# Feed-forward bias copied into the PSUM banks by ScalarE, and list and count products that read runs

**Profile.** One profiled execution on the slowest core, in us unless ns is written; L12 is line 12 of the kernel. 1 busy time (PEld: TensorE's weight loads), 2 busy tenths in 40 slices (PEclk: granted clock), 3 DMA queues, 4 the chain that ended last, 5 costly groups with the idle time before them and its releaser, 6 DMA issues. The chain is left out here.

```text
span 737.0 us, 11142 instructions
## 1 busy us (share of the span) xinstructions
PE 677.6 (92%) x3683; PEld 515.8 (70%) x3683; DVE 600.2 (81%) x1442; ACT 486.1 (66%) x1017; POOL 401.2 (54%) x360
## 2 busy tenths in 40 slices
PE   4999999999799989999999999999999999986840
PEld 3776687777577767777787777777778777764620
DVE  6667586799489769998988999889899899799781
ACT  3333133857467766886697677769766778588793
POOL 8220075467465646764854867575547714766413
PEclk9997999999899999999999999999999999999975
DMA  7920033653373447346544735743665352554542
GB/s 230 238 66 15 1 92 92 142 127 108 116 150 92 153 122 154 106 140 123 146 136 132 157 112 167 118 137 128 152 144 153 112 101 86 154 112 129 127 100 83
DMA packets 39695, 91.20 MB, mean 124 GB/s; under 512 B 10419, under 2 KB 11718, under 8 KB 39638
## 3 DMA queue, kind: packets, MB, share of 16 engines
q0 software_dynamic: 31392, 82.48, 43.5%
q1 hardware_dynamic: 8246, 8.02, 3.9%
HBM read 49.97 MB, written 20.99 MB: 96 GB/s over the span
## 5 line engine op out<-in xcount | busy, mean ns | idle before, releaser
L516 ACT ACTIVATE squares<-rows,nmean 125x512 bf16<-125x512 f32 x200 | 142.2, 713 | 30.3 <-DVE nmean L858 11.8
L436 POOL DMA_DIRECT2D x_rows<-be_all x40 | 51.2, 1469 | 70.1 <-ACT rows L534 41.7
L910 PE MATMUL pP<-wo_hi,aT_hi 128*125 128x512 f32 x160 | 68.3, 427 | 3.0 <-DVE aT_lo L816 3.0
L383 POOL DMA_INDIRECT out_dram<-rows,node_idx x40 | 45.8, 1145 | 45.7 <-ACT rows L560 37.3
L379 POOL DMA_INDIRECT xd<-in_x_dram,dst_idx x40 | 51.3, 1282 | 32.9 <-PE pT L970 21.6
L560 ACT ACTIVATE rows<-rows,shift,rs 125x512 f32<-125x512 f32 x80 | 60.4, 806 | 13.0 <-DVE shift L883 10.9
L910 PE MATMUL pP<-xTs_hi,wv_hi 128*128 128x500 f32 x160 | 67.7, 423 | 0.0
L910 PE MATMUL pP<-xTd_hi,wq_hi 128*128 128x500 f32 x160 | 64.9, 406 | 0.0
L910 PE MATMUL pP<-xTs_hi,wk_hi 128*128 128x500 f32 x160 | 64.4, 402 | 0.0
L910 PE MATMUL pP<-wo_lo,aT_hi 128*125 128x512 f32 x160 | 64.1, 401 | 0.3 <-issue 0.3
L910 PE MATMUL pP<-wo_hi,aT_lo 128*125 128x512 f32 x160 | 63.9, 399 | 0.3 <-issue 0.3
(11 more groups left out here) (183 smaller groups left out, 1809.9 us busy)
## 6 DMA issues: line engine op xcount, KB each, us to landing
x_rows<-be_all POOLq DMA_DIRECT2D x40, 512.0 KB
dst_row<-in_dst_dram SPq DMA_DIRECT2D x9, 250.5 KB
q<-in_L_gnn_Wq_dram SPq DMA_DIRECT2D x1, 1024.0 KB, 5.7
rows<-in_L_gnn_Wk_dram SPq DMA_DIRECT2D x1, 1024.0 KB
rows<-in_L_gnn_Wv_dram SPq DMA_DIRECT2D x1, 1024.0 KB, 6.4
x_rows<-in_L_gnn_Wo_dram SPq DMA_DIRECT2D x8, 128.0 KB
xd<-in_x_dram,dst_idx POOLq DMA_INDIRECT x40
xs<-in_x_dram,src_idx POOLq DMA_INDIRECT x40
```

The lines of the kernel that those rows point to most:

```text
L383: pool.indirect_dma_start(out, bass.IndirectOffsetOnAxis(ap=table[:, column:column + 1].bitcast(U32), axis=0), rows, None, bounds_check=N ...
L436: pool.dma_start(xr_wide[n], be2_all[:, :].rearrange("p (a d) -> p a d", a=1).broadcast_to([P, 2, D]), accum_op=ALU.add).then_inc(s[f"be_a ...
L516: ins = act.activation(squares[:, t, :], w[n][:, t, :], ACT.Square, bias=nmean[c][n][:, t:t + 1], accum_out=sq[c][n][:, t:t + 1])
L910: ins = pe.matmul(acc, left(a, k), right(b, k), start=(k == 0 and a == b), stop=(k == KC - 1 and a == 1))
```

**Starting point.**

| | us |
|---|---|
| time, median of 3 executions (lowest, highest) | 736.78 (735.37, 739.01) |
| the profiled execution's own time | 738.67 |
| its span in the profile | 737.0 |
| TensorE busy / weight loads | 677.6 (92%) / 515.8 (70%) |
| VectorE busy | 600.2 (81%) |
| ScalarE busy | 486.1 (66%) |
| GpSimd busy | 401.2 (54%) |
| mean granted TensorE clock | 0.961 of full speed |

**Reference program.**

```python
q = (h @ Wq).reshape(n, H, DK); k = (h @ Wk).reshape(n, H, DK); v = (h @ Wv).reshape(n, H, DK)
e = jnp.einsum('ehd,ehd->eh', k[src], q[dst]) / np.sqrt(DK)
m = jax.ops.segment_max(e, dst, num_segments=n)
ex = jnp.exp(e - m[dst])
z = jax.ops.segment_sum(ex, dst, num_segments=n)
a = jax.ops.segment_sum((ex / z[dst])[:, :, None] * v[src], dst, num_segments=n)
x = _layernorm(h + a.reshape(n, DM) @ Wo, ln1_g, ln1_b)
f = jax.nn.relu(x @ W1 + b1) @ W2 + b2
return _layernorm(x + f, ln2_g, ln2_b)        # then, outside: _layernorm(h + this)
```

**Patch.**

- The bias b2 + be1 becomes a float32 tile on all partitions (`bias_all`, made by two loads, the second adding). For each job ScalarE writes zeros over `pF[0][:, 0:125]` and the bias into `pF[1]` (step `seed`), and after the ReLU the bias into `pF[0]`. F1 and F2 then add to what the banks hold (`start=False`), and the two bias products of each job, with the preparation of the bias in three parts, are gone. One product per bank (`BITS`) is run once ahead of them.
- The count and list products read one-hot tiles stored so that the columns of one product are adjacent (before, 8 elements apart). VectorE's build of the high one-hots now reads the digit with a stride of 0 innermost.
- The softmax sums are turned by a product with 8 columns (one for each head) in place of a 128-column turn.
- In the last round the final normalisation of N0, E0 and E1 runs on VectorE (`z9`) in place of ScalarE (`z`).
- The load that adds be2 reads it from DRAM in place of a tile.
- All numbers in `PLAN` are new, so the order of the steps of every engine differs. The plan itself, 150 lines of numbers, is left out below.

```diff
         hots = x_all[:, 0:4, :].rearrange("p a b -> p (a b)").bitcast(BF16)
         hot_low = [hots[:, P * T8 * b:P * T8 * (b + 1)].rearrange("p (n t) -> p n t", t=T8) for b in range(2)]
-        hot_high = [hots[:, 2 * P * T8 + NL * T8 * b:2 * P * T8 + NL * T8 * (b + 1)].rearrange("p (n t) -> p n t", t=T8) for b in range(2)]
+        hot_high = [hots[:, 2 * P * T8 + NL * T8 * b:2 * P * T8 + NL * T8 * (b + 1)].rearrange("p (t n) -> p t n", t=T8) for b in range(2)]
         values = [w_all[:, 0:3, :].rearrange("p a b -> p (a b)").bitcast(BF16)[:, 2 * NL * T8 * b:2 * NL * T8 * (b + 1)]
-                  .rearrange("p (v n t) -> p v n t", v=2, t=T8) for b in range(2)]
+                  .rearrange("p (v t n) -> p v t n", v=2, t=T8) for b in range(2)]
...
         row_total, row_off = small[:, 880:881].bitcast(BF16)[:, 0:1], small[:, 882:883]
         bits = w_all[:, 6, :].bitcast(BF16)
-        low_b, high_b, column_b = (bits[:, 80 * n:80 * n + 80] for n in range(3))
+        low_b, high_b = (bits[:, 80 * n:80 * n + 80] for n in range(2))
+        column_b = hots[:, 2 * (P + NL) * T8:2 * (P + NL) * T8 + NL]
         dst_low_i, dst_high_i = (att[0:R, 0, CT * n:CT * n + CT].bitcast(I32) for n in range(2))
         dst_low_b, dst_high_b, repeat_total = (att[:, 0, 100 + CT * n:140 + CT * n].bitcast(BF16)[:, 0:CT] for n in range(3))
...
-            for tile, vec in ((g1_all, g1), (be2_all, be2), (g2_all, g2)):
+            for tile, vec in ((g1_all, g1), (g2_all, g2)):
                 sp.dma_start(tile[:, :], to_all(vec, D)).then_inc(s["all_loaded"], 16)
+            sp.dma_start(bias_all[:, :], to_all(b2, D)).then_inc(s["b2_loaded"], 16)
             wo_rows = Wo.rearrange("(h m d) n -> h d m n", h=HEADS, m=KC)
             for h in range(HEADS):
                 sp.dma_start(stage["o"][HD * h:HD * h + HD, :, :], wo_rows[h]).then_inc(s["wo_loaded"], 16)
-            on.wait_ge("bias_zero", 1)
-            on.wait_ge("bias_steps", 6)
-            with nc.allow_non_contiguous_dma("short columns, once"):
-                sp.dma_start(bias_dram.rearrange("a (k p) -> p a k", p=P), bias_parts[:, :, :]).then_inc(s["bias_kept"], 16)
...
                       allow_small_or_imprecise_dtypes=True).then_inc(s["iota_done"], 1)
+            pool.iota(column_b, pattern=[[1, NL]], base=0, channel_multiplier=0,
+                      allow_small_or_imprecise_dtypes=True).then_inc(s["iota_done"], 1)
             pool.iota(part_col[:, :], pattern=[[0, 1]], base=0, channel_multiplier=1,
                       allow_small_or_imprecise_dtypes=True).then_inc(s["iota_done"], 1)
             pool.memset(eps_col[:, :], EPS).then_inc(s["init_done"], 1)
...
+                elif step == "BIAS":
+                    on.wait_ge("b2_loaded", 16)
+                    pool.dma_start(bias_all[:, :], to_all(be1, D), accum_op=ALU.add).then_inc(s["bias_loaded"], 16)
                 elif step == "SAVE":
                     on.wait_ge("fill_ready", 1)
                     pool.dma_start(fill_dram.rearrange("(t e) a -> t (e a)", e=R), fill_nodes).then_inc(s["fill_written"], 16)
@@ -428,15 +423,17 @@
                     slot, what = step.split(".")
                     n = SLOTS.index(slot)
                     if what == "be":
...
                         if slot[0] == "N":
                             on.wait_ge("n1_done", nth("act.norm", slot, i))
                         else:
                             on.wait_ge("hx_done", 4 * i + 2 * (n - 2) + 2)
-                        pool.dma_start(xr_wide[n], be2_all[:, :].rearrange("p (a d) -> p a d", a=1).broadcast_to([P, 2, D]),
+                        pool.dma_start(xr_wide[n], bass.AP(tensor=be2.tensor, offset=be2.offset, ap=[[0, P], [0, 2], [1, D]]),
                                        accum_op=ALU.add).then_inc(s[f"be_added_{slot}"], 16)
                     elif what == "out":
-                        on.wait_ge("rows_done", nth("act.z", slot, i))
+                        if ("dve.z9", slot, i) in steps_done:
+                            on.wait_ge("last_rows_done", nth("dve.z9", slot, i))
+                        else:
+                            on.wait_ge("rows_done", nth("act.z", slot, i))
                         for t in range(2):
                             scatter(w_wide[n][:, t, :], node_idx if slot[0] == "N" else edge_idx, 4 * i + 2 * (n % 2) + t, f"out_{slot}")
             for slot in SLOTS:
...
@@ -550,6 +547,16 @@
                         on.wait_ge("b1_done", 1)
                         on.wait_ge("h_filled", nth("pe.F1", slot, i))
                         act.activation(hT[:, :], pF[0][:, 0:R], ACT.Relu, bias=b1_col[:, :]).then_inc(s["h_done"], 1)
+                        on.wait_ge("h_done", nth("act.F1", slot, i))
+                        act.activation(pF[0][0:R, :], bias_all[0:R, :], ACT.Copy).then_inc(s["seeded_1"], 1)
+                    elif what == "seed":
+                        on.wait_ge("bits_set", 1)
+                        on.wait_ge("bias_loaded", 16)
+                        before = job_before(i, slot)
+                        if before:
+                            on.wait_ge("x2_done", 2 * nth("dve.x2", before[1], before[0]))
+                        act.activation(pF[0][:, 0:R], ident[:, 0:R], ACT.Copy, scale=0.0).then_inc(s["cleared"], 1)
+                        act.activation(pF[1][0:R, :], bias_all[0:R, :], ACT.Copy).then_inc(s["seeded_0"], 1)
                     elif what == "sq":
                         squares_of(2)
                     elif what == "sq3":
...
+
+            def one_hot_high(dest, parts, digits, name):
+                dve.tensor_tensor(dest[0:parts, :, :], column_b[0:parts, :].rearrange("p (a n) -> p a n", a=1).broadcast_to([parts, T8, NL]),
+                                  digits.rearrange("p (t a) -> p t a", a=1).broadcast_to([parts, T8, NL]), ALU.is_equal)\
+                    .then_inc(s[name], 1)
 
             def one_hot(dest, parts, width, digits, name):
                 dve.tensor_tensor(dest[0:parts, 0:width, :], iota_b[0:parts, 0:width, :],
...
                     one_hot(hot_low[b], P, P, low_b[:, T8 * c:T8 * c + T8], "hot2")
-                    one_hot(hot_high[b], P, NL, high_b[:, T8 * c:T8 * c + T8], "hot2")
+                    one_hot_high(hot_high[b], P, high_b[:, T8 * c:T8 * c + T8], "hot2")
                     on.wait_ge("hot2", 2 * c + 2)
                     dve.tensor_tensor(values[b][:, 1], hot_high[b], column_b[:, T8 * c:T8 * c + T8]
-                                      .rearrange("p (a t) -> p a t", a=1).broadcast_to([P, NL, T8]), ALU.mult).then_inc(s["column_set"], 1)
+                                      .rearrange("p (t a) -> p t a", a=1).broadcast_to([P, T8, NL]), ALU.mult).then_inc(s["column_set"], 1)
                 elif step == "LIST":
...
-                        .then_inc(s["rz_done"], 1)
+                    dve.reciprocal(rz[:, :, :].rearrange("p t h -> p (t h)"), pS[0:R, 0:4 * HEADS]).then_inc(s["rz_done"], 1)
                     on.wait_ge("rz_done", i + 1)
                     on.wait_ge("rzb_done", i)
...
+                    elif what == "z9":
+                        on.wait_ge("shifted", nth("dve.r3", slot, i))
+                        for t in range(2):
+                            ins = dve.tensor_scalar(w[n][:, t, :], w[n][:, t, :], rs[3][n][:, t:t + 1], shift[n][:, t:t + 1],
+                                                    ALU.mult, ALU.add)
+                        ins.then_inc(s["last_rows_done"], 1)
                     elif what == "r3":
...
                     on.wait_ge("hot", 2 * c + 2)
                     for t in range(T8):
-                        ins = pe.matmul(pS[:, 0:NL], hot_low[c % 2][0:R, :, t], hot_high[c % 2][0:R, :, t],
+                        ins = pe.matmul(pS[:, 0:NL], hot_low[c % 2][0:R, :, t], hot_high[c % 2][0:R, t, :],
                                         start=(c + t == 0), stop=(c == CT // T8 - 1 and t == T8 - 1))
...
                     for t in range(T8):
-                        ins = pe.matmul(pF[0][:, 0:2 * NL], hot_low[c % 2][:, :, t],
-                                        values[c % 2][:, :, :, t].rearrange("p v n -> p (v n)"),
+                        ins = pe.matmul(pF[0][:, 0:2 * NL].rearrange("p (v n) -> p v n", v=2), hot_low[c % 2][:, :, t],
+                                        values[c % 2][:, :, t, :],
                                         start=(c + t == 0), stop=(c == NL // T8 - 1 and t == T8 - 1))
                     ins.then_inc(s["listed"], 1)
+                elif step == "BITS":
+                    on.wait_ge("list_done", 1)
+                    on.wait_ge("fill_ready", 1)
+                    for bank in pF:
+                        ins = pe.matmul(bank[:, :].rearrange("p (a d) -> p a d", a=KC), below[:, :],
+                                        below[:, :].rearrange("p (a d) -> p a d", a=1).broadcast_to([P, KC, P]), start=True, stop=True)
+                    ins.then_inc(s["bits_set"], 1)
```

(108 more changed lines are left out.)

106 lines of the change are left out of this document (27 added, 79 removed).

**Estimate beforehand.** TensorE was taken to set the pace from about 40 to 600 us. From 736.8 us, 30 us of TensorE work came off and 8 us of new waits were added, giving about 714 us, range 700 to 732.

**Outcome.** Faster: a run takes 2.4% less time than it did.

| | before | after |
|---|---|---|
| time, median (lowest, highest), us | 736.08 (734.72, 739.01) | 718.37 (717.61, 720.41) |
| ratio of after to before, 95% interval | | 0.9759 (0.9722 to 0.9795) |
| span of the profiled execution, us | 737.0 | 716.8 |
| TensorE busy, us | 677.6 | 653.2 |
| ScalarE busy, us | 486.1 | 532.2 |

The time fell by 17.7 us. TensorE lost 24.4 us of work, and its idle time grew from 59.4 us (737.0 - 677.6) to 63.6 us.

The account below looks back on a forecast made before the run.

Parts of the forecast that it names:

- That TensorE sets the pace, so that its work comes off the time nearly whole: From about 40 to 600 us TensorE is full, so work leaving it, together 30 us, should come off nearly whole.
- List products down by 12 us: On TensorE, the 80 list products, 301 ns each, should fall to about their weight loads, 147 ns, saving 12 us.
- Bias products: 17.3 us off, 8 us given back in waits: Removing 80 bias products saves TensorE 17.3 us; 8 us return as waits around ScalarE's copy between ReLU and second product.
- ScalarE takes 61 us more and stays under TensorE: Three bank writes for each of 40 jobs add 61 us, lifting ScalarE from 77 to about 88 in 100 in steady stretch.
- The softmax sums, 1 us off: On TensorE, softmax-sum products shrink from 128 columns to 8, but weight loads of 5.9 us stay, saving 1 us.
- The end of the kernel, where the new copies and the final rows moved to VectorE should cancel: In the last 37 us, ScalarE's added copies and the final rows moved to VectorE about cancel.
- The way to the other side, TensorE waiting 1 us in each of 40 jobs: In-order feed-forward chain makes TensorE wait 1 us or more per job; with a longer tail, about 745 us; slower 0.09.

**Why the prediction was right, and where its steps were off.**

The forecast was 714 us (700 to 732) and faster. Measured were 718.4 us, 17.7 us less. That the total came out near was in part luck. The work taken from TensorE in the list and count products was 20.0 us where 12 were counted, but waits for VectorE that were put at nothing took about half of it back. The exchange of the bias products for copies, counted as 9 us, gave nothing that can be told from noise. And about 7 us of the 17.7 were there in only two of three sets of runs and stay unexplained.

**Main cause: the list and count products that read runs.** With only this part taken out of the changed kernel, the time was 739.4 us, 1.0007 of the kernel before, against 728.0 us (0.9861) for the changed kernel on the same chip: 11.4 us by the medians, 10.8 by the ratios. With only this part put into the kernel before, 9.6 us came off by the medians and 12.3 by the ratio (0.9833, interval 0.9772 to 0.9894). So it carries the whole of the gain measured on that chip (10 us) in either order of the steps. The list products went from 24.1 to 7.4 us of TensorE time and the count products from 6.8 to 3.5.

**That TensorE sets the pace, so that its work comes off the time nearly whole.** Right for direction, too simple for the size. When the runs alone took 19.5 us from TensorE, it came to wait 11.4 us between 40 and 100 us, 9.2 of them for VectorE, and 9.6 to 12.3 us were left of the gain. Forecast were no waits there. VectorE's build of two of the one-hot forms had become slower: 128x640 elements took 860 and 825 ns in place of 484 and 492. A part may have come back by the clock: over the same stretch the granted mean rose from 0.86, with TensorE busy 60 of 60 us, to 0.94 with it busy 48.6. That is worth at most 5 us.

**List products down by 12 us.** Too small: 16.7 us, and another 3.3 us of the count products that the sum left out. The floor was taken from the weight loads, 147 ns each in the kernel before. In that kernel they hardly overlapped each other: 80 took 11.5 us, 144 ns each. In the changed kernel they do: 80 have a mean of 148 ns and a busy time of 6.8 us, 85 ns each. So the length of a load in the old trace was not a floor for the pair. On the side of the reads, the Trainium skill, page SBUF — State Buffer, section "Door 1: The DMA port swizzle", in its note on SBUF "cachelines", says that reads that stay within one 16-byte line run at full bandwidth and each step to a new line costs. The trace agrees: columns 16 bytes apart took 301 ns for 160, adjacent ones 92 ns (7.4 us over 80). The clock is not what made the difference: in the changed kernel with the columns 16 bytes apart again, a product took 306 ns at a granted clock of 1.00 and 311 at 0.79.

**Bias products: 17.3 us off, 8 us given back in waits.** This is the step that failed. On one chip the kernel without any bias took 719.5 us, with the bias products 726.5, with ScalarE's copies 728.0. So the products cost 7.1 us by the medians (4.1 by the ratios) and the copies 8.6: the exchange gave nothing, where 9 us were counted. On another chip the copies were ahead of a kernel with the products by 2.5 us (719.75 against 722.3, be2 there also from its tile), so its sign is not settled, only that it is small. Of these 9 us, 6.7 are one term that the sum left out: removing the products of 17.3 us lengthened the second products behind them from 41.8 to 48.5 us, net 10.6. They are as long (48.1 us) when neither a product nor a copy goes ahead of them, so the copies do not cause it. That a bias product ahead covers their start is a reading that was not isolated. The 8 us of waits were sized about right: in the changed kernel TensorE waits 7.5 us for the copies and clears (5.3 + 2.2).

**ScalarE takes 61 us more and stays under TensorE.** Right for the cost, 58.7 us (24.2 + 23.6 + 10.9), and for staying under TensorE. Its share in the steady stretch was lower than forecast, 81 to 83 of 100 us against 88, and its busy time over the span rose by 46.1 us (486.1 to 532.2), as other work left it.

**The softmax sums, 1 us off.** Wrong in sign: 6.0 to 9.8 us, since the turn took one record for each of 40 and the product takes two for each. Whether this reached the time was not tried.

**The end of the kernel, where the new copies and the final rows moved to VectorE should cancel.** About right: from the start of the last second product to the end of the span there were 25.4 us before (711.6 to 737.0) and 23.5 after (693.3 to 716.8).

**The way to the other side, TensorE waiting 1 us in each of 40 jobs.** The mechanism is real, but it did not come with this change. With the copies in the kernel before, its old order and be2 from DRAM, the time was 782.4 us, and TensorE waited 40.4 us for the copies, the clears and the normalised rows of ScalarE. In the changed kernel the same three waits are 14.1 us (5.3 + 2.2 + 6.6):

```profile
PE pT L1028 <- ACT rows L531: 6.6, 2, 3.7
PE pF L1045 <- ACT pF L551: 5.3, 4, 2.1
...
PE pF L1037 <- ACT pF L558: 2.2, 2, 1.9
```

The wait for the rows does not come from the copies, as it is 8.0 us with the bias products back. That the copies need an order made for them fits this, but no other place of the copies in the old order was tried. With the bias products in place (0.9802), the new order gave nothing that can be told from the old order with the same runs (0.9833).

**What stays open.** The same changed kernel was at 0.976 of the kernel before in two sets of runs and at 0.986 in one, on another chip than the last. In the slower set VectorE waited 14.9 us at the step that takes up the gathered edge rows, in place of 3.4 and 7.1. The same chip showed 3.2 us there for the kernel without bias, so the wait depends on more than the chip, and some of the 8.6 us between these two kernels may be this wait. Reading be2 from DRAM was suspected and is not the cause: with be2 from its tile this wait was 10.5 us. The 7 us between the sets are so not explained, and the main cause above accounts for about 11 of the 17.7 us of the first measurement.

**What to carry to other kernels.**

Where a product's moving operand is built on the chip, store it so that one product's columns are adjacent; that took two thirds of the time of 80 products away. But it made VectorE's build slower, and of 20 us of TensorE work about 11 came off the time. Before work is moved from the full engine to a freer one, ask what it did for its neighbours: products of 17.3 us cost this kernel only 4 to 7 us, and without them the products behind took 6 us longer. Copies put into a chain of engines in fixed order have to be planned with the order: with a new order the copies came out within 5 us of the products, and added to the old order by hand, together with a changed load, they cost 43.6 us.

**What the runs showed of the hardware.**

- On VectorE the high one-hots of 128x640 bfloat16 went from 484 to 860 ns, and the column values from 492 to 825 or 853 ns, when an operand got a stride of 0 innermost. The Trainium skill, page VectorE: DVE Perf Modes, section "Mode 2×_1P — pack two bf16 into one 32-bit read", asks for a step of 1 or -1 for two results a cycle; the trace agrees, with a factor of 1.7 to 1.8.
- On TensorE, 160 moving columns 16 bytes apart took 301 ns and adjacent ones 92 ns. The slow form did not follow the granted clock: 306 ns at 1.00, 311 at 0.79.
- Weight loads overlap one another: 148 ns mean and 85 ns apiece by busy time, in the list products after. Beside the slow products of the kernel before they were 147 ns and 144 ns apiece.
- The granted clock of TensorE over 40 to 100 us was 0.86 and 0.89 in two kernels with TensorE busy all of it, and 0.94 with it busy 48.6 or 53.2 of 60 us.
- Between the two chips the kernel before differed by 1 us (737.6 and 736.6, each beside the changed kernel), the changed kernel by 8 (728.0 and 719.75). Each chip had one set of the changed kernel, so it is not shown that the chip is the cause.
